# Building edge matrices: one decision per group of 32 target nodes between a narrow and a general sequence

**Trace summary.** The page is one execution under the profiler, slowest core; times in us unless marked ns, Lnnn a source line. Parts: engine busy times, 40 slices in busy tenths (PEclk is TensorE's granted clock), DMA queues, the critical chain, the costliest instruction groups (busy, mean ns, idle before and its releaser), DMA issues. The chain is left out here.

```text
span 3260.0 us, 66828 instructions
## 1 busy us (share of the span) xinstructions
PE 2667.9 (82%) x21196; PEld 2403.3 (74%) x21197; DVE 1711.0 (52%) x3570; ACT 1348.4 (41%) x2775; POOL 919.2 (28%) x1152
## 2 busy tenths in 40 slices
PE   3888888869999995677787877777787768949999
PEld 2777777769999993566666666666666656749999
DVE  7877778764344436444444444444444453345455
ACT  2544445423333321344444444444444420226766
POOL 2121112100000001565665566566656500000000
PEclk7999999979999997555555555555555569869989
DMA  2333333310000003443434344443334360037172
GB/s 68 113 101 102 111 101 107 100 60 2 2 2 2 2 2 102 113 103 99 105 101 101 102 104 102 99 106 101 102 100 104 92 258 1 1 156 298 54 261 78
DMA packets 224920, 302.73 MB, mean 93 GB/s; under 512 B 104275, under 2 KB 190550, under 8 KB 219318
## 3 DMA queue, kind: packets, MB, share of 16 engines
q1 hardware_dynamic: 185814, 219.65, 21.3%
q0 software_dynamic: 38880, 79.68, 9.9%
HBM read 227.18 MB, written 72.03 MB: 92 GB/s over the span
## 5 line engine op out<-in xcount | busy, mean ns | idle before, releaser
L1090 POOL DMA_INDIRECT layer_R<-source_terms,layer_srcs x810 | 770.5, 951 | 569.4 <-DVE layer_zp L1135 285.8
L1273 PE MATMUL layer_zp<-layer_Wa,layer_at 64*128 64x192 f32 x1620 | 595.2, 538 | 216.7 <-issue 187.8
L1273 PEld LDWEIGHTS layer_zp<-layer_Wa,layer_at 64*128 64x128 f32 x1620 | 489.6, 324 | 271.7 <-issue 235.3
L533 PE MATMUL build_win<-build_M,build_S 128*128 128x200 bf16 x5264 | 502.1, 253 | 128.2 <-DVE build_M L450 117.9
L533 PEld LDWEIGHTS build_win<-build_M,build_S 128*128 128x128 bf16 x5264 | 443.0, 99 | 183.6 <-DVE build_M L450 115.2
L778 PE MATMUL layer_acc<-layer_U,graph_CT 128*128 128x192 f16 x6250 | 518.9, 247 | 19.8 <-DVEq L707 19.8
L778 PEld LDWEIGHTS layer_acc<-layer_U,graph_CT 128*128 128x128 f16 x6250 | 516.9, 98 | 21.6 <-issue 19.9
L1297 PEld LDWEIGHTS layer_acc<-layer_hot,layer_G 128*98 128x98 f32 x1644 | 286.8, 287 | 94.8 <-issue 91.3
L1297 PE MATMUL layer_acc<-layer_hot,layer_G 128*98 128x32 f32 x1644 | 292.4, 349 | 73.6 <-issue 47.3
L1135 DVE TENSOR_TENSOR layer_zp<-layer_zp,layer_R 128x1152 f32<-128x1152 f32 x135 | 183.8, 1361 | 279.1 <-remote 279.1
L1227 ACT ACTIVATE layer_y<-layer_zp 128x1152 f32<-128x1152 f32 x135 | 152.6, 1130 | 352.5 <-DVE layer_zp L1135 323.2
(11 more groups left out here) (245 smaller groups left out, 2887.5 us busy)
## 6 DMA issues: line engine op xcount, KB each, us to landing
layer_ring<-W_blocks SPq DMA_DIRECT2D x41, 1600.0 KB, 8.4
W_blocks<-build_Wwin SPq DMA_DIRECT2D x400, 100.0 KB, 1.8
layer_at<-in_attr SPq DMA_DIRECT2D x135, 192.0 KB
C_blocks<-build_Cblk SPq DMA_DIRECT2D x25, 800.0 KB, 3.5
layer_C<-C_blocks SPq DMA_DIRECT2D x25, 800.0 KB, 19.9
layer_rows<-target_rows SPq DMA_DIRECT2D x135, 144.0 KB
layer_R<-source_terms,layer_srcs POOLq DMA_INDIRECT x810
layer_Qs<-target_terms SPq DMA_DIRECT2D x135, 36.0 KB
```

The lines of the kernel that those rows point to most:

```text
L533: mm = pe.matmul(out, S[:, b, part, 2 * i + u, :, :].rearrange("p a z -> p (a z)"), M[:, i, u, :, :].rearrange("p a z -> p (a z)"), start= ...
L1090: nc.gpsimd.indirect_dma_start(R[:, h, u, :], None, P_d, bass.IndirectOffsetOnAxis(ap=srcs[:, s * SE + u:s * SE + u + 1], axis=0)).then_in ...
L1273: mm = pe.matmul(out[u], at[:, h, u * P:(u + 1) * P], Wa[:, :], start=(u % 2 == 0), stop=False, skip_group_check=True)
```

**Timings so far.**

| | before |
|---|---|
| median of 3 runs | 3259.61 us (3258.55 to 3260.39) |
| the profiled execution | 3261.73 us, span 3260.0 us |
| building stage, from 60 to 672 us of the span | 612 us |
| busy in it: TensorE, weight load, VectorE, ScalarE, GpSimd | 526.5, 472.6, 480.4, 296.3, 121.2 us |
| granted TensorE clock in it, DMA share | 0.98, 0.36 |
| matmuls of S by M (L533) | 5264 (12 per window are 4800) |
| target one-hots (L450) | 516 operations for 400 windows |

**Reference program.**

```python
src = concatenate([_s, _d, _loop]); dst = concatenate([_d, _s, _loop])   # then sorted by dst
def spmm(feat):                                             # layer 0, ten times
    msg = feat[col] * w[:, None]
    return jax.ops.segment_sum(msg, row, num_segments=n)
def _gcn_conv(x, edge_index, W, b):                         # layer 2, counts
    h = x @ W
    return jax.ops.segment_sum(h[src], dst, num_segments=n) + b
def gcn_conv(x, edge_index, edge_weight, W, b, n_nodes):    # layer 3, weights
    norm = dinv[row] * ew * dinv[col]
    return jax.ops.segment_sum((x @ W)[row] * norm[:, None], col, num_segments=n) + b
```

**Patch.** Before, each window of a group held two tests of the group's flag on VectorE and on TensorE: one around the fourth tile and one around whatever lies past four tiles. After, each engine tests the flag at the group's start and runs one of two copies of the group: with flag 0 a straight sequence of three tiles per window with no tests in it, with flag 1 or 2 a sequence with the fourth tile always in it and the test for more than four. Both copies stand one behind the other in the code, so the code of a group is longer on both engines, and a narrow group jumps over the whole wide copy. One semaphore increment per window on VectorE (`s_taken`) is gone too.

```diff
--- before.py
+++ after.py
@@ -443,7 +443,7 @@
                                         sw[:, bass.ds(b, 1), 1 + part, :, :].rearrange("p o t z -> p (o t) z").unsqueeze(2).to_broadcast(TILE),
                                         ALU.mult)
 
-            def targets(b, i, w, past):
+            def targets(b, i, w, wide):
 
                 def onehots(first, end):
                     shape = [P, end - first, HALF, 2]
@@ -453,8 +453,7 @@
                         ALU.is_equal)
 
                 dve.wait_ge(s_built, w + 1)
-                dve.sem_inc(s_taken, 1)
-                with dve.If(past > 0):
+                if wide:
                     onehots(FEW, CH)
                 onehots(0, FEW).then_inc(s_made, 1)
 
@@ -483,21 +482,29 @@
 
             def group(b, g):
 
+                def ranges(wide):
+
+                    for i in range(GW):
+                        if i == 0:
+                            dve.wait_ge(s_cols, g * NCOL + NCOL)
+                        targets(b, i, g * GW + i, wide)
+                        if wide:
+                            with dve.If(past > 1):
+                                first, ends = group_range(dve, regs, g)
+                                with dve.If(ends[i] > first + (2 * i + CH)):
+                                    with dve.Fori(first + (2 * i + CH), ends[i], 1) as t:
+                                        one_more(b, i, t)
+                        if i == 0:
+                            dve.wait_ge(s_built, g * GW + GW)
+                            sources(b * -1 + 1, g + 1)
+                        else:
+                            weighted(b * -1 + 1, i - 1, g + 1)
+
                 past = group_over(dve, over, g)
-                for i in range(GW):
-                    if i == 0:
-                        dve.wait_ge(s_cols, g * NCOL + NCOL)
-                    targets(b, i, g * GW + i, past)
-                    with dve.If(past > 1):
-                        first, ends = group_range(dve, regs, g)
-                        with dve.If(ends[i] > first + (2 * i + CH)):
-                            with dve.Fori(first + (2 * i + CH), ends[i], 1) as t:
-                                one_more(b, i, t)
-                    if i == 0:
-                        dve.wait_ge(s_built, g * GW + GW)
-                        sources(b * -1 + 1, g + 1)
-                    else:
-                        weighted(b * -1 + 1, i - 1, g + 1)
+                with dve.If(past < 1):
+                    ranges(False)
+                with dve.If(past > 0):
+                    ranges(True)
 
             sources(0, 0)
             for part in range(3):
@@ -555,24 +562,32 @@
 
                 for q in range(WPT // GW):
                     g = j * (WPT // GW) + q
+
+                    def ranges(wide):
+
+                        for i in range(GW):
+                            w = g * GW + i
+                            pe.wait_ge(s_evac, 2 * w + 1)
+                            pe.wait_ge(s_made, w + 1 + 2 * GW)
+                            products(q % 2, i, range(FEW - 1))
+                            if wide:
+                                products(q % 2, i, range(FEW, CH))
+                                with pe.If(past > 1):
+                                    first, ends = group_range(pe, regs, g)
+                                    with pe.If(ends[i] > first + (2 * i + CH)):
+                                        with pe.Fori(first + (2 * i + CH), ends[i], 1):
+                                            pe.reg_add(more, more, 1)
+                                            pe.wait_ge(s_xmade, pe.snap(more))
+                                            more_products(i).then_inc(s_xused, 1)
+                            products(q % 2, i, range(FEW - 1, FEW)).then_inc(s_built, 1)
+                            if before and q == 0 and i == 1:
+                                turn(j - 1, 1 - b)
+
                     past = group_over(pe, over, g)
-                    for i in range(GW):
-                        w = g * GW + i
-                        pe.wait_ge(s_evac, 2 * w + 1)
-                        pe.wait_ge(s_made, w + 1 + 2 * GW)
-                        products(q % 2, i, range(FEW - 1))
-                        with pe.If(past > 0):
-                            products(q % 2, i, range(FEW, CH))
-                        with pe.If(past > 1):
-                            first, ends = group_range(pe, regs, g)
-                            with pe.If(ends[i] > first + (2 * i + CH)):
-                                with pe.Fori(first + (2 * i + CH), ends[i], 1):
-                                    pe.reg_add(more, more, 1)
-                                    pe.wait_ge(s_xmade, pe.snap(more))
-                                    more_products(i).then_inc(s_xused, 1)
-                        products(q % 2, i, range(FEW - 1, FEW)).then_inc(s_built, 1)
-                        if before and q == 0 and i == 1:
-                            turn(j - 1, 1 - b)
+                    with pe.If(past < 1):
+                        ranges(False)
+                    with pe.If(past > 0):
+                        ranges(True)
 
             node_tile(0, 0, False)
             with pe.Fori(0, NT // 4) as four:
```

**Outcome.** The kernel now needs 2.2% more time.

| | before | after |
|---|---|---|
| median of 8 runs | 3259.41 us | 3328.99 us (3322.72 to 3337.18) |
| ratio | | 1.0216, 95% interval 1.0205 to 1.0227 |
| span of the profiled execution | 3260.0 us | 3328.0 us |
| building stage | 60 to 672 us | 60 to 742 us |
| TensorE busy in it, granted clock | 526.5 us, 0.98 | 546.2 us, 0.94 |

The kernel became 69.6 us slower, 2.2%. The building stage grew by 70 us, so all of it lies there.

What follows compares the result with a forecast made beforehand. The prediction took VectorE to pace most groups of the building stage; 8 to 10 us freed at its group edges, about 7 us after losses, took 3260 us to 3252 us, range 3237 to 3325.

Steps and rivals of the forecast that it cites:

- VectorE sets the pace in most groups: Building stage, 612 of 3260 us: VectorE paces most groups; it waits 61.5 us for TensorE's products of the group before.
- The 74.4 us: Building stage: time TensorE, busy 527 us, was said to wait for VectorE's target one-hots.
- VectorE's gain: VectorE's group edges in the building stage: 8 to 10 us freed, about 7 us left after losses in TensorE-bound groups.
- the gap before the group's first one-hots: VectorE, 0.52 us per group, 16.4 us over the stage: mostly stays, 1 to 3 us go.
- the gap before the source one-hots: VectorE, 0.17 us in a group, 6.8 us over the stage: most goes, as narrow groups lose a test.
- TensorE's branches: TensorE's tests in the building stage lie in runs of matmuls without a gap, so removing them gives nothing.
- The cost of code loading on TensorE: Jumps over the wide body might stall for code: strongest way to a slower result; slower overall had chance 0.32.
- A stall at the jump: One code-loading stall of 4 to 5 us in each of 71 narrow groups, ending near 3610 us.
- the small form: Some tenths of a microsecond more at each group's start, ending near 3280 us.
- the code seemed held: VectorE's loop turns back for 0.52 us at most, so its code seems held; the longer body may just fit.

**Why the prediction was wrong.**

**The main cause.** The change makes the kernel 69.6 us slower (3259.41 to 3328.99 us) because TensorE, whose code is streamed in while it runs, must jump over the copy of the group that isn't wanted, and in places finds the code behind it not yet loaded. With TensorE's half of the change alone the kernel took 3328.02 us, with VectorE's half alone 3253.77 us. Intervals of over 2 us between two matmuls rose from 6 (26.1 us) to 28 (98.1 us). When 60 matmuls that never run were put into one skipped branch of each group of the old kernel, so that one jump went over 137 instructions, and nothing else was changed, it lost 17 us. With 90 of them, a jump over 197, it lost 75 us. With the 60 spread over four branches, so that no jump went over more than 47, it lost 5.7 us. When the skipped wide copy of the new kernel was cut from about 200 to about 135 instructions, the loss fell from 69 to 24 us. (Instructions are counted from the program, a matmul as its weight load and its product.)

**How one reads it.** In 23 places between a narrow group's last matmul and the next group TensorE stands for 2 to 4 us, in all of them with a 16 KB packet of code moving in the gap. Where the packet starts with the gap, TensorE goes on 1.6 to 3.0 us after it has ended. Over the stage two such packets never start much closer than 3.1 us apart (2.97 at least) except at the turns of the loop, so by an estimate a piece of code that is first asked for at a jump costs about 3 us. Most ways from group to group show no such pause, and the share that does rises with the length of what is jumped over. Over about 200 instructions it was 2 of 34; over about 260, 7 of 11; over a wide copy of about 200 and then the next group's narrow copy, 7 of 14; over about 260 and then a narrow copy, 7 of 7. Behind a wide group, where no wide copy is jumped over, it was 0 of 28. Why one jump of a kind pauses and the next does not stays open.

The Trainium skill, "Runtime: NRT & Kernel Launch", section "Instruction fetch mechanics", says that code comes in 16 KiB blocks, sequentially, and that a taken branch out of the present window must wait for a fetch. The traces agree: 16 packets per turn of the loop before, 23 or 24 after, whichever copies run, and the pauses at jumps. The same section gives TensorE 128 KiB of code memory; a forward jump of 200 instructions, by an estimate 13 KB at the 64 bytes that the Trainium skill, "Perfetto Trace Analysis", section "The 4-stage abstract model", gives an instruction, would then be safe if that memory were filled ahead. The measurement speaks against that: with one jump over 197 instructions in every group, pauses of up to 2.8 us stand at the jump.

**A second part on top.** Many pauses also cost clock. The granted clock of the stage fell from 0.98 to 0.94, with 20 stretches at the lower level (1.2 of 2.4 GHz) where there were 5. Each of the 20 begins within or behind another one of the 28 long intervals; at the other 8 the clock stayed up. TensorE's busy time rose by 19.6 us (526.5 to 546.2) for the same matmuls. Two stretches of the new kernel hold 76 matmuls each without a pause (stretch, us, busy us and count, granted clock, DMA share, GB/s):

```profile
375.80:382.50 6.70, 6.69 (x76) 1.00 0.22 54
114.20:122.50 8.30, 8.30 (x76) 0.79 0.17 42
```

Both come behind an interval of over 2 us, but only in the second is the clock at its lower level, for part of it, and it takes 1.6 us more. So of the stage's 70 us about 50 are idle time of TensorE (682 less 546.2, against 612 less 526.5) and about 20 are longer busy time. The intervals of over 2 us grew by 72 us, more than the idle time, because TensorE at the same time waited less for VectorE inside a group: the intervals ahead of the later windows of a group fell from 89 to 70 us. No run held the clock up with the pauses left in, so the second figure is read from the traces, not isolated.

**What bounds the stage.** The prediction said that VectorE sets the pace in most groups and waits for TensorE in some. Before, that was so only in part. The 74.4 us that TensorE was said to wait for VectorE's one-hots hold 17.8 us at four turns of the long loop, where the one-hots had been ready for about 4 us. That leaves about 57 us, against 78.7 us that VectorE waited for TensorE (61.5 ahead of the source one-hots, 17.2 ahead of the target one-hots). After, it did not hold at all: VectorE's wait for TensorE ahead of the source one-hots rose from 61.5 to 168.2 us, and with TensorE pacing, VectorE's gain no longer shows. TensorE's half alone (1.0214) and the whole change (1.0216) cannot be told apart.

**VectorE's gain.** It was put at 8 to 10 us, of which about 7 would arrive. With that half alone 5.4 us arrived, so the size was about right. The split was not: the gap before the group's first one-hots, said to stay for the most part, vanished, and the gap before the source one-hots, said to go, grew from 0.17 to 0.54 us in the same group, as a wait for TensorE. That 23 us of "issue" gave 5.4 shows how a wait is handed on: the waits for TensorE and for the source columns took the place of it.

**TensorE's branches.** That the old tests inside runs of matmuls gave nothing back was argued from their standing without a gap. No run isolates it; TensorE's half alone shows no gain that stands clear of its loss.

**The step that failed.** The cost of code loading on TensorE was treated as a rare way out, not as a term of the sum. A stall at the jump was priced at 5 us in every one of the 71 narrow groups, 3610 us, and then held unlikely; the small form was put at some tenths of a microsecond per group, 3280 us. What happened lies between: 23 pauses of 2 to 4 us besides the loop's turns, and the clock behind them. The row to take seriously was already there: 5.09 us of "issue" where the long loop turns says that TensorE's code isn't held but streamed, 16 packets a turn, and the change lengthened its longest forward jump from some 20 instructions to about 200, and to about 260 in the first group of each 128 target nodes. The argument that the code seemed held was made from VectorE's loop, and it was right only for VectorE.

**What to carry to other kernels.**

Where an engine's loop is longer than what it holds, skipped code isn't free: look for packets of code in the DMA queues and for "issue" at the turn of the loop, and count the instructions between a branch and its target before testing less often. Several tests with short jumps cost less here than one test with a long one, and a branch that never runs can be what makes the jump long. On an engine whose body turns back without a pause, like VectorE here, the same rewriting is harmless and gained 5.4 us.

**What the runs showed of the hardware that was not expected.**

The cost of skipped code on TensorE is far from proportional. Over 100 groups, about 47 instructions skipped in each of four windows cost 5.7 us, 137 at once 17 us, and 197 at once 75 us, though the last also loads more code (165 packets for 152). In the first two, 4.3 and 6.1 us of the loss lie at the turns of the loop. A piece of code asked for at a jump kept TensorE standing about 3 us, of which the transfer itself was 0.9 to 1.6 us. The granted clock fell to its lower level behind 20 of the 28 intervals of over 2 us, for 5 such stretches before.
